# Attentions 0 and 1 of a four-block transformer: turned scores from TensorE in place of transposed probabilities

**Trace summary.** How to read it: one execution, slowest core, us unless ns; L and a number is a source line. 1 busy time by engine, 2 the same in 40 slices (tenths; PEclk the granted TensorE clock), 3 DMA queues, 4 the chain that set the end, 5 groups by cost and what they waited for, 6 DMA issues and landing times.

```text
span 301.6 us, 8484 instructions; the slowest of 8 cores (299.5 to 301.6 us)
## 1 busy us (share of the span) xinstructions
PE 289.9 (96%) x2968; PEld 247.3 (82%) x2968; DVE 220.1 (73%) x733; ACT 226.7 (75%) x697; POOL 132.8 (44%) x204
## 2 busy tenths in 40 slices
PE   7799899999998999999999999999999999999992
PEld 3688798789877887788898899999797897779871
DVE  3399986867699899999854569562456487977785
ACT  2289999685899999997898599774326489568680
POOL 2110242235624583996544425870021550692681
PEclk9999999999999999999999999999999999999998
DMA  6999999000100000400003100000000000000001
GB/s 156 259 270 208 244 306 379 37 4 2 36 2 1 3 2 0 142 1 2 2 0 99 47 0 2 1 3 2 0 2 1 2 2 1 2 2 1 2 3 70
DMA packets 8826, 17.34 MB, mean 58 GB/s; under 512 B 848, under 2 KB 5712, under 8 KB 8144
## 3 DMA queue, kind: packets, MB, share of 16 engines
q1 hardware_dynamic: 8784, 16.80, 19.5%
HBM read 16.28 MB, written 0.52 MB: 56 GB/s over the span
## 4 chain that ended last, share of the span: by engine, by line
PE 85%; ACT 7%; DMA 2%; DVE 2%; issue 2%; SPq 0%; POOLq 0%; POOL 0%; ACTq 0%; DVEq 0%
PE bank L663 50%; PE bank L668 14%; PE bank L797 6%; PE bank L835 4%; PE bank L673 3%; ACT Pr L997 3%; PE bank L779 3%; PE bank L859 2%; DMA W<-w_q 2%; PE bank L824 2%; ACT Pr L1014 2%; ACT Pr L1005 1%; DVE Pr L1218 1%; PE bank L810 1%; ACT X L935 0%
## 5 line engine op out<-in xcount | busy, mean ns | idle before, releaser
L1005 ACT ACTIVATE Pr<-bank,nmax 128x128 f32<-128x128 f32 x256 | 72.4, 423 | 18.5 <-DVE nmax L1223 18.4
L1404 POOL TENSOR_TENSOR Pr<-Pr,prec 128x512 f32<-128x512 f32 x64 | 65.5, 1042 | 32.2 <-DVE prec L1236 32.0
L663 PE MATMUL bank<-XT,W 128*128 128x128 f32 x512 | 66.4, 280 | 2.4 <-DMA W<-w_q 1.7
L663 PEld LDWEIGHTS bank<-XT,W 128*128 128x128 f32 x512 | 61.4, 193 | 8.5 <-issue 2.3
L1014 ACT ACTIVATE Pr<-bank 128x512 f32<-128x512 f32 x96 | 54.0, 648 | 3.7 <-PE bank L668 3.6
L1223 DVE TENSOR_REDUCE nmax<-bank 128x4 f32<-128x512 f32 x64 | 41.5, 683 | 19.9 <-PE bank L779 10.6
L668 PE MATMUL bank<-C,Pr 128*128 128x128 f32 x384 | 52.7, 275 | 0.1
L668 PEld LDWEIGHTS bank<-C,Pr 128*128 128x128 f32 x384 | 43.5, 141 | 6.6 <-issue 3.4
L1230 DVE TENSOR_REDUCE psum<-Pr 128x4 f32<-128x512 f32 x64 | 43.0, 672 | 5.6 <-ACT Pr L1005 5.4
L1376 POOL TENSOR_SCALAR rstd<-mv 128x1 f32<-128x1 f32 x32 | 6.2, 192 | 81.1 <-DVE mv L1282 80.7
L997 ACT ACTIVATE Pr<-Pr,nmax 128x128 f32<-128x128 f32 x128 | 41.0, 423 | 0.3 <-DVE nmax L1218 0.2
(11 more groups left out here) (112 smaller groups left out, 479.0 us busy)
## 6 DMA issues: line engine op xcount, KB each, us to landing
RV<-row_vec SPq DMA_DIRECT2D x1, 2304.0 KB, 20.0
W<-w_k SPq DMA_DIRECT2D x5, 256.0 KB, 12.1
W<-w_q SPq DMA_DIRECT2D x5, 256.0 KB, 12.0
W<-w_v SPq DMA_DIRECT2D x5, 256.0 KB, 12.2
W<-w_f SPq DMA_DIRECT2D x1, 1024.0 KB, 14.9
W<-w_g SPq DMA_DIRECT2D x1, 1024.0 KB, 17.1
W<-w_k SPq DMA_DIRECT2D x1, 1024.0 KB, 18.6
W<-w_v SPq DMA_DIRECT2D x1, 1024.0 KB, 11.8
```

The source lines that it names most:

```text
L663: last = pe.matmul(dst, a, b, start=(k == 0), stop=(k == len(lhsTs) - 1))
L1005: last = act.activation(p[:, i * P:(i + 1) * P], scores_of(u)[:, i * P:(i + 1) * P], ACT.Exp, bias=nm[:, i:i + 1])
L1404: pool.tensor_tensor(p, p, on_ring(prec, "sums", u)[:, :].unsqueeze(2).to_broadcast([P, UH, P]), ALU.mult).then_inc(p_scaled, 1)
```

**Old kernel.**

| | before |
|---|---|
| median of 3 runs | 303.3 us (303.19 to 305.26) |
| the profiled execution | 303.35 us, span 301.6 us (slowest core) |
| spans of the eight cores | 299.5 to 301.6 us |
| share of the chain that ended last | TensorE 85%, ScalarE 7%, DMA 2%, VectorE 2% |
| ScalarE, probabilities evicted after the transposes (L1014) | 40 in the first 125 us, mean 644 ns; 96 in all |
| ScalarE, exponentials of one head (L997, L1005) | 384, mean 423 ns |
| VectorE, row sums (L1230) | 64, 43.0 us, mean 672 ns |
| VectorE, row maxima by reduction (L1223) | 64, mean 683 ns |
| TensorE, granted clock | 1.00 up to 280 us, 0.95 in the last stretch |

**Computes.**

```python
# one post-norm block after another on x: 32 batches of 128 tokens, D = 256, 16 heads
def _mha(x, kv, Wq, Wk, Wv, mask, causal):          # attentions 0 (causal, kv = x) and 1 (kv = context)
    m = mask[:, None]
    Q = jnp.einsum('bsd,hdk->bhsk', x, Wq) * m
    K = jnp.einsum('bsd,hdk->bhsk', kv, Wk) * m
    V = jnp.einsum('bsd,hdk->bhsk', kv, Wv) * m
    energy = jnp.einsum('bhsk,bhtk->bhst', Q, K)
    lengths = jnp.sum(energy[:, :, 0, :] != 0, axis=-1)
    cols = jnp.arange(S)
    energy = jnp.where(cols[None, None, None, :] >= lengths[:, :, None, None], -jnp.inf, energy)
    if causal:
        energy = jnp.where(cols[None, :] > cols[:, None], -jnp.inf, energy)
    score = jax.nn.softmax(energy / jnp.sqrt(jnp.asarray(dk, energy.dtype)), axis=-1)
    out = jnp.einsum('bhst,bhtk->bhsk', score, V) * m
...
# block 0: attentions 0 and 1 (heads of 16, no output weight), then a ReLU feed-forward of 256
# block 1: attention 2 (mask_SxS2), attention 3 (context, mask_B), GELU feed-forward of 1024
# block 2: attention 4 (context, heads of 64), block 3: attention 5 (context, heads of 16)
def mha(q_in, k_in, v_in, wq, bq, wk, bk, wv, bv, wo, bo, mask):
    ...
    scores = jnp.einsum('bhqd,bhkd->bhqk', Q, K) / math.sqrt(DK)
    if mask is not None:
        scores = jnp.where(mask == 0, jnp.float32(-1000000000.0), scores)
    attn = jax.nn.softmax(scores, axis=-1)
    out = jnp.einsum('bhqk,bhkd->bhqd', attn, V)
    out = out.transpose(0, 2, 1, 3).reshape(Bq, Lq, D)
    return out @ wo + bo
```

**Change tried.** In attentions 0 and 1 the probabilities are no longer transposed. The scores S are still formed and serve for the maxima alone. The negated maxima of all 16 heads are cut into three bf16 parts whose sum is exact ("parts", VectorE), turned by one bf16 product (MT) and evicted. The step T then forms the scores a second time with keys on the partitions, one fp32 product of 32 rows by 128 columns a head, and adds length mask and minus the maximum with one bf16 product of 16 rows by 128 columns a head. The exponential is one instruction of 512 columns a unit and yields the operand of PV directly; for attention 0 GpSimd sets the keys behind the query to zero ("cut"). In attentions 2 to 5 the row sums come from ScalarE with the exponential (accum_out), and VectorE only inverts them. Of the evictions that ScalarE did, some of each kind go to VectorE, by lane, and every step has a new place in PLACES (that part of the diff and the helpers for it are left out here).

```diff
+def turned_scores(u):
+
+    return att(u // UNITS) in NO_OUT_WEIGHT
 
 
...
+    "summed": [it[1] for it in pick("ACT", {"exp"}) if not turned_scores(it[1])],
+    "row_max": [it[1] for it in pick("DVE", {"max"}) if not turned_scores(it[1])],
+    "aside": [it[1] for it in pick("DVE", {"max"}) if att(it[1] // UNITS) == 0],
+    "parts": [it[1] for it in pick("DVE", {"parts"})],
+    "max_turned": [it[1] for it in pick("PE", {"MT"})],
+    "turned": [UNITS * it[1] + i for it in pick("PE", {"T"}) for i in range(UNITS)],
+    "cut": [it[1] for it in pick("POOL", {"cut"})],
...
+                elif kind == "MT":
+
+                    n = it[1]
+                    pe.wait_ge(parts_done, done("parts", n))
+                    once(rows_found, 5)
+                    pe.matmul(tile_of(it)[:, 0:P], on_ring(max_parts, "parts", n)[:, :], ident_b[:, :], start=True,
+                              stop=True).then_inc(tile_full, 1)
+                elif kind == "T":
+
+
+                    n = it[1]
+                    evicted(("MT", n))
+                    q, k2 = on_ring(Q, "narrow", n), on_ring(K2, "narrow", n)
+                    turned = [banks[BANK_OF[("turned unit", UNITS * n + i)]] for i in range(UNITS)]
+                    for j in range(UH):
+                        for i in range(UNITS):
+                            rows = slice(COLS * i, COLS * (i + 1))
+                            pe.matmul(turned[i][:, j * P:(j + 1) * P], k2[rows, j // 2, j % 2, :],
+                                      q[rows, j // 2 * P:(j // 2 + 1) * P], start=(j == 0), stop=False,
+                                      skip_group_check=True)
+                    for j in range(UH):
+                        for i in range(UNITS):
+                            rows = slice(COLS * i, COLS * i + 4 * UH)
+                            last = pe.matmul(turned[i][:, j * P:(j + 1) * P],
+                                             on_ring(length_mask, "length", n)[rows, j, :],
+                                             on_ring(max_rows, "max_turned", n)[rows, :], start=False, stop=(j == UH - 1),
+                                             skip_group_check=True)
+                            if j == UH - 1:
+                                last.then_inc(s_turned, 1)
                 elif kind == "PV":
 
                     n = it[1]
                     for i in range(UNITS):
-                        evicted(("TP", UNITS * n + i))
+                        if att(n) == 0:
+                            once(cut_done, done("cut", UNITS * n + i))
+                        elif att(n) == 1:
+                            once(probs, done("exp", UNITS * n + i))
+                        else:
+                            evicted(("TP", UNITS * n + i))
...
                 elif kind == "TP":
 
                     u = it[1]
-                    if att(u // UNITS) in NO_OUT_WEIGHT:
-                        pe.wait_ge(probs, done("exp", u))
-                    else:
-                        pe.wait_ge(p_scaled, done("scale", u))
+                    pe.wait_ge(p_scaled, done("scale", u))
...
+                elif kind == "MT":
+
+                    n = it[1]
+                    i = AT["max_turned"][n]
+                    if i >= len(max_rows):
+                        wait_scored(act.wait_ge, INDEX["max_turned"][i - len(max_rows)])
+                    act.activation(max_rows[i % len(max_rows)][:, :], tile_of(it)[:, 0:P], ACT.Copy).then_inc(tile_act, 1)
+                elif kind == "exp" and turned_scores(it[1]):
+
+                    u = it[1]
+                    p, freed_by = Pr[P_HOME[("turned", u)]], P_FREED_BY[("turned", u)]
+                    if freed_by is not None:
+                        act.wait_ge(tile_full, done("tile", freed_by))
+                    act.wait_ge(s_turned, done("turned", u))
...
+                    total = on_ring(psum, "summed", u)
+                    j = AT["summed"][u]
+                    if j >= len(psum):
+                        act.wait_ge(p_inverted, done("sums", INDEX["summed"][j - len(psum)]))
                     if att(u // UNITS) in MASKED_BY_SQUARE:
                         act.wait_ge(maxima, done("max", u))
                         for i in range(UH):
                             last = act.activation(p[:, i * P:(i + 1) * P], p[:, i * P:(i + 1) * P], ACT.Exp,
-                                                  bias=nm[:, i:i + 1], scale=-1.0)
+                                                  bias=nm[:, i:i + 1], scale=-1.0, accum_out=total[:, i:i + 1])
                         last.then_inc(probs, 1)
                         continue
                     if freed_by is not None:
...
                     for i in range(UH):
                         last = act.activation(p[:, i * P:(i + 1) * P], scores_of(u)[:, i * P:(i + 1) * P], ACT.Exp,
-                                              bias=nm[:, i:i + 1])
+                                              bias=nm[:, i:i + 1], accum_out=total[:, i:i + 1])
                     last.then_inc(probs, 1)
...
+            for v in max_parts:
+                by_rows = v[:, :].rearrange("p (i r j) -> p i r j", i=UNITS, j=UH)
+                dve.memset(by_rows[:, :, 0, :], -BIG)
+                dve.memset(by_rows[:, :, 4:8, :], 0.0)
...
+                elif kind == "parts":
+
+                    n = it[1]
+                    i = AT["parts"][n]
+                    nm, r = on_ring(nmax_all, "parts", n), on_ring(rest, "parts", n)
+                    part = [on_ring(max_parts, "parts", n)[:, :].rearrange("p (i r j) -> p r i j", i=UNITS, j=UH)[:, k]
+                            for k in range(4)]
+                    if i >= len(max_parts):
+                        dve.wait_ge(tile_full, done("tile", ("MT", INDEX["parts"][i - len(max_parts)])))
+                    once(constants_done, 1)
+                    dve.wait_ge(maxima, max(done("max", UNITS * n + u) for u in range(UNITS)))
+                    values, left = [v[:, :].rearrange("p (i j) -> p i j", j=UH) for v in (nm, r)]
+                    dve.tensor_copy(part[1], values).then_inc(part_done, 1)
+                    dve.wait_ge(part_done, 3 * i + 1)
+                    dve.tensor_tensor(left, values, part[1], ALU.subtract).then_inc(part_done, 1)
+                    dve.wait_ge(part_done, 3 * i + 2)
+                    dve.tensor_copy(part[2], left).then_inc(part_done, 1)
+                    dve.wait_ge(part_done, 3 * i + 3)
+                    dve.tensor_tensor(part[3], left, part[2], ALU.subtract).then_inc(parts_done, 1)
...
+                elif kind == "TP":
+
+                    u = it[1]
+                    p, freed_by = Pr[P_HOME[("turned", u)]], P_FREED_BY[("turned", u)]
+                    if freed_by is not None:
+                        dve.wait_ge(tile_full, done("tile", freed_by))
+                    dve.tensor_copy(p[:, :], tile_of(it)[:, :]).then_inc(tile_dve, 1)
...
+                    if turned_scores(u):
+                        n = u // UNITS
+                        i = AT["parts"][n]
+                        if i >= len(nmax_all):
+                            once(parts_done, i - len(nmax_all) + 1)
+                        at = u % UNITS * UH
+                        nm = on_ring(nmax_all, "parts", n)[:, at:at + UH]
+                        if att(n) in MASKED_BY_SQUARE:
+                            once(causal_in, 16)
+                            k = AT["aside"][u]
+                            if k >= len(aside):
+                                once(maxima, done("max", INDEX["aside"][k - len(aside)]))
+                            for j in range(UH):
+                                last = dve.tensor_tensor_reduce(on_ring(aside, "aside", u)[:, j * P:(j + 1) * P],
+                                                                scores_of(u)[:, j * P:(j + 1) * P],
+                                                                causal, -1.0, FAR, ALU.add, ALU.min, nm[:, j:j + 1])
+                            last.then_inc(maxima, 1)
+                        else:
+                            dve.tensor_reduce(nm, scores_of(u)[:, :].rearrange("p (h t) -> p h t", t=P), AX_X, ALU.max,
+                                              negate=True).then_inc(maxima, 1)
+                        continue
+                    i = AT["row_max"][u]
                     if i >= len(nmax):
-                        dve.wait_ge(probs, done("exp", INDEX["max"][i - len(nmax)]))
+                        dve.wait_ge(probs, done("exp", INDEX["row_max"][i - len(nmax)]))
...
                     if att(u // UNITS) in MASKED_BY_SQUARE:
                         p, freed_by = Pr[P_HOME[("exp", u)]], P_FREED_BY[("exp", u)]
...
                 elif kind == "sums":
 
                     u = it[1]
                     i = AT["sums"][u]
                     dve.wait_ge(probs, done("exp", u))
-                    dve.tensor_reduce(on_ring(psum, "sums", u)[:, :],
```

(189 more changed lines are left out.)

11 lines of the change are left out of this document (6 added, 5 removed), and 173 rows, old and new, of the table PLACES.

**Estimate beforehand.** TensorE was taken as the bound, busy 289.9 of 301.6 us. Its added 15.6 us nearly matched the 14 to 17.5 removed; 1 to 3 us of waits and one sum less at the end made about 2.8 less: 300.5 us, from 293 to 308.

**Effect.** Change in run time: +2.7%.

The changed kernel took 312.2 us (median of 6 runs, 310.4 to 313.3) against 304.3 us for the kernel before in the same series: ratio 1.0268, 95% interval 1.0232 to 1.0304, so 8 us slower. In some executions the cores of one die run at a lower clock and take some per cent longer; the medians are of all executions, the ratios leave those out.

The account below looks back on a forecast made before the run.

Parts of the forecast that it names:

- TensorE's own sum: Attentions 0 and 1, eight executions a core: transposes removed 14 to 17.5 us, new products add 15.6 us, nearly the same.
- strongest case against itself: Attentions 0 and 1: weight loads limit turned scores to 64 to 72 ns; 3.4 against 1.9 us, ending near 312 us.
- the relief of the other engines: Stretch beside attentions 0 and 1: less ScalarE and VectorE work, both over 90% busy, buys 1 to 3 us of waits.

**Why the prediction was wrong.**

**The main cause.** The forecast was 300.5 us, at most 308; the kernel took 312.2. The change made TensorE's work 2.6 us shorter and lost more than 10 us around it: its idle time rose from 11.7 to 20.2 us on the slowest core, and part of its work ran at a lower clock. In attentions 0 and 1 TensorE runs dry while the first loads still keep the DMA engines busy: it waits for VectorE, it stalls for up to 3.7 us at one instruction, and its clock falls behind the gaps. From attention 2 on, the accumulation in ScalarE's exponentials, with its wait for a free buffer, delays the probabilities. With the late loads held, three in four masked maxima of attention 0 left out and the accumulation left out, the kernel took 302.1 us, 0.993 of the kernel before (0.988 to 0.998), against 312.2 us with none of that: together they cover the loss and 2 us of the 2.6 as well. How it divides among them is less certain: alone they gave back 1.9, 1.4 and 2.9 us by the medians, and the first two of these are not clear of the noise, though by the mean span of the eight cores all three are (1.4, 1.4 and 3.3 us). Two things stay open. The maxima and the row sums left out here are work that the kernel before does too, and it was not run without them; TensorE idled there for only 1.1 us between 20 and 40 us and 0.6 between 100 and 285, so there was little for them to give back. And the new order of steps and the evictions given to VectorE, which came with the change, were never put back alone, so their share in VectorE's load is not known.

**TensorE's own sum: right, and a little cautious.** The prediction set 1.95 us for the new products of one attention against 1.75 to 2.2 us of transposes, nearly even. The turned scores took 9.4 us in eight executions, their bf16 products 3.7 and the turning of the maxima 1.7, together 1.85 us each; 17.4 us of transposes went. Its strongest case against itself, weight loads that hold the turned scores to the pace of the existing ones and 312 us in the end, named the measured time, but by luck: the 32 records of an execution took 1.17 us, 37 ns each, not 64 to 72. The Trainium skill, "TensorE: Matmul & The Clock Gate", section "LDWEIGHTS (loading the stationary operand)", has a load take its columns divided by 1.2 in ns whatever its rows, and section "The mechanism" has loads overlap running products only where the row groups differ; the products here take turns on four groups of 32 rows. By the first rule alone, an estimate, 32 loads of 128 columns in a row would take 3.4 us; the trace's 1.17 us agrees with the overlap of the second.

**The step that failed: what the relief of the other engines is worth.** The prediction said that ScalarE loses evictions and short exponentials and VectorE 43 us of sums, that both are over 90% busy between 20 and 40 us, and that 1 to 3 us of waits would go there. Instead TensorE's idle time between 20 and 40 us rose from 1.1 to 5.8 us. The sums are those of attentions 2 to 5 and were never in that stretch: the first starts at 87 us in the trace of the kernel before. What VectorE got in the first 100 us is the cutting of the maxima (8.8 us: 2.1, 2.6, 2.6 and 1.5 in four steps, eight times each) and its share of evictions: its work there grew from 75.6 to 81.0 us, while ScalarE's fell from 79.1 to 43.0. Two engines that shared the stage became one that carries it and one that idles. Between 60 and 100 us, too, TensorE idled for 2.6 us in place of 1.0, nearly all of it in waits for VectorE.

**Banks, which the prediction left out.** The products land in eight banks, and a bank is free only when what it held has been read. The transposes took one bank a unit as the probabilities came. The turned scores need four of the eight banks at once, and for the first two batches one of the four had held a later batch's scores until VectorE had taken their maxima. TensorE waited 2.0 us there on every core. With constant rows in place of the maxima, so that no turned score read one, it still waited 2.4 us and the kernel took 313.8 us: the wait is for the banks, not for the numbers. With three in four of attention 0's masked maxima left out the wait fell to 1.0 us and the kernel took 310.8 us.

**The stall and the clock, also left out.** On four cores of eight TensorE stood for 1.1 to 3.7 us ahead of the fifth of sixteen bf16 products, in the profile as "issue" (idle without a wait), with nothing in the program to wait for and the DMA engines 96% busy or more; the slowest core had the longest. With the late loads held until three batches had their turned scores, and what is wanted early put ahead of them, it was gone on all eight cores and the kernel took 310.3 us; a shorter one, 2.2 us on the slowest core, then stood behind a stretch in which the DMA engines were 95% busy, while their share fell from 0.97 to 0.30. The page of the profile has two DMA queues for instructions (0.43 and 0.16 MB), so instructions come over the same DMA engines as the loads. That the missing thing is the next instructions is argued, not shown, but it agrees with the Trainium skill, "Runtime: NRT & Kernel Launch", section "Instruction fetch mechanics": the instruction stream is refilled in blocks by a DMA queue of its own. The same section calls the cost of a block's boundary mostly hidden; if the stall is such a boundary, it was not hidden with the DMA engines full, up to 4.9 us in one run. Behind the gaps the granted clock between 20 and 40 us was 0.88 to 0.91 on seven of eight cores, where before it was 1.00 on all, and four products of 256 columns took 2.08 us in place of 1.13: from 36 to 42 us the granted clock was 0.50, the lower of the two levels (1.2 and 2.4 GHz). Three of the seven cores had no stall: there the clock fell behind shorter waits alone, mostly for VectorE (on one, TensorE was busy for 2.2 of 4 us and then had 0.50 for 2 us). On the slowest core 12% of one stretch of 20 us and 6% of the next were lost, by estimate 3.6 us of full speed.

**The accumulation, counted as free.** Each exponential of attentions 2 to 5 is followed by a read of the accumulator, 194 or 245 ns by the means of its two groups, which overlaps the next exponential in part: without them ScalarE was busy for 21.3 us less, 83 ns a head. ScalarE had room for that in its total, but the way from a maximum to the probabilities has not: between 100 and 285 us TensorE was busy for 182.6 us with the accumulation, the row sums and ScalarE's wait for their buffers, and for 184.3 us without, and the kernel took 309.3 in place of 312.2 us.

**What to carry to other kernels.**

A sum of work on the bottleneck engine holds only where the engine is fed; ask of each replaced step how many banks it wants at once and which engine frees them, and count the relief of an engine by stage, not over the whole kernel. Where loads still fill the DMA engines, an engine can also run short of work through a stall that no wait in the program explains, and a gap on TensorE may cost its clock on top. Before a change is dropped for its time, look whether its own work became shorter, as here, and what stands around it.

**What the runs showed of the hardware.**

Two things were not expected. TensorE stalls at a fixed instruction while loads run, by an amount that differs from core to core: 0 to 3.7 us in one execution of the changed kernel, nothing at that instruction on any core with the loads held. The spread of the cores goes with it: in the profiled executions their spans lay within 5.8 us with the loads as they were, 2.6 us with them held, and 0.8 us with the loads held and the maxima and sums left out (over all the executions behind the ratios 2.0 to 6.5, 2.5 to 4.2 and 0.8 to 3.4 us). And ScalarE's accumulated sum is a second instruction, 185 ns at its shortest, of which 83 ns a head were net in this kernel.
